# Attention scores and masks by halves of the array's rows, and another order at the group ends of a scan

**Profile.** One profiled execution on the slowest core, in us unless ns is written; L12 is line 12 of the kernel. 1 busy time (PEld: TensorE's weight loads), 2 busy tenths in 40 slices (PEclk: granted clock), 3 DMA queues, 4 the chain that ended last, 5 costly groups with the idle time before them and its releaser, 6 DMA issues. The chain is left out here.

```text
span 2544.4 us, 32506 instructions
## 1 busy us (share of the span) xinstructions
PE 2370.6 (93%) x12122; PEld 1828.5 (72%) x12122; DVE 1665.9 (65%) x2163; ACT 1314.6 (52%) x1902; POOL 1329.2 (52%) x875
## 2 busy tenths in 40 slices
PE   6997899999999999999999999999779986989986
PEld 5875688788788788778778778878668763555643
DVE  5555787687588588588578578678455525574424
ACT  3214576477477467467567567657423223325533
POOL 2221498598499489489579669759622210000000
PEclk9998899999999999999999999999889998999998
DMA  5321333233233233233223333323124302000001
GB/s 133 96 73 57 104 114 104 86 98 114 75 111 114 79 94 109 88 101 111 86 90 110 100 90 110 98 79 109 54 71 102 100 14 77 2 2 2 2 2 47
DMA packets 163260, 203.98 MB, mean 80 GB/s; under 512 B 24380, under 2 KB 86080, under 8 KB 162976
## 3 DMA queue, kind: packets, MB, share of 16 engines
q1 hardware_dynamic: 163104, 201.90, 26.2%
HBM read 198.37 MB, written 3.15 MB: 79 GB/s over the span
## 5 line engine op out<-in xcount | busy, mean ns | idle before, releaser
L1883 POOL TENSOR_TENSOR mamba_w_lo<-mamba_raw,mamba_w_hi 128x512 fp32r<-128x512 f32 x272 | 435.1, 1608 | 311.0 <-ACT mamba_w_hi L1711 311.0
L76 PE MATMUL psum<-mamba_hT_lo,mamba_w_hi 128*128 128x512 f32 x1152 | 461.9, 401 | 3.0 <-DVE mamba_bc L1974 3.0
L77 PE MATMUL psum<-mamba_hT_hi,mamba_w_hi 128*128 128x512 f32 x1152 | 456.2, 396 | 0.0
L78 PE MATMUL psum<-mamba_hT_hi,mamba_w_lo 128*128 128x512 f32 x1152 | 456.0, 396 | 0.0
L1902 POOL TENSOR_SCALAR mamba_L<-mamba_A,mamba_ts 128x256 f32<-128x256 f32 (+1 forms) x256 | 335.0, 1322 | 0.1
L2006 DVE TENSOR_TENSOR mamba_L<-mamba_L,mamba_cb 128x1536 f32<-128x1536 f32 x128 | 310.2, 2423 | 22.1 <-ACT mamba_L L1760 14.3
L1974 DVE SCALAR_TENSOR_TENSOR mamba_hid<-psum,mamba_cw,mamba_hid 128x1022 f32<-128x1022 f32 (+2 forms) x192 | 245.2, 1277 | 19.4 <-ACT mamba_hid L1718 14.9
L76 PEld LDWEIGHTS psum<-mamba_hT_lo,mamba_w_hi 128*128 128x128 f32 x1152 | 216.9, 188 | 53.3 <-DVE mamba_bc L1974 3.3
L78 PEld LDWEIGHTS psum<-mamba_hT_hi,mamba_w_lo 128*128 128x128 f32 x1152 | 216.9, 188 | 52.5
L77 PEld LDWEIGHTS psum<-mamba_hT_hi,mamba_w_hi 128*128 128x128 f32 x1152 | 217.1, 188 | 49.1
L2033 DVE SCALAR_TENSOR_TENSOR mamba_zs_lo<-mamba_z,mamba_dgn,mamba_zs_hi 128x512 fp32r<-128x512 f32 x128 | 117.2, 921 | 175.1 <-ACT mamba_zs_hi L1783 175.1
(11 more groups left out here) (278 smaller groups left out, 4988.9 us busy)
## 6 DMA issues: line engine op xcount, KB each, us to landing
mamba_A<-mamba_a_dram SPq DMA_DIRECT2D x128, 512.0 KB, 4.7
mamba_raw<-in_win SPq DMA_DIRECT2D x144, 256.0 KB, 2.6
mamba_raw<-in_wout SPq DMA_DIRECT2D x128, 256.0 KB, 2.6
mamba_Eb<-mamba_e_dram SPq DMA_DIRECT2D x128, 128.0 KB, 3.0
ffn_raw<-in_w SPq DMA_DIRECT2D x80, 128.0 KB, 3.6
ffn_scl<-in_s SPq DMA_DIRECT2D x80, 128.0 KB, 3.7
ffn_scl<-in_s SPq DMA_DIRECT2D x86, 64.0 KB, 2.3
ffn_raw<-in_w SPq DMA_DIRECT2D x20, 256.0 KB, 2.6
```

What stands on the lines that cost most here:

```text
L76: e.matmul(out, wh, ml, start=start, stop=False)
L77: e.matmul(out, wh, mh, start=False, stop=False)
L78: return e.matmul(out, wl, mh, start=False, stop=stop)
L1883: e.tensor_tensor(w.lo[:, k % NSPLIT, :], raw[:, k % NRAW, :], w.hi_read[:, k % NSPLIT, :], ALU.subtract).then_inc(s["w_lo"], 1)
```

**Starting point.**

| what | before |
|---|---|
| time, median of three | 2547.78 us |
| profiled execution, its time and its span | 2546.22 us, 2544.4 us |
| TensorE busy | 2370.6 us (93%) |
| VectorE, ScalarE, GpSimd busy | 1665.9, 1314.6, 1329.2 us |
| 2220 to 2260 us (scores of the first two blocks): TensorE, VectorE busy | 30.56, 35.62 of 40 us |
| 2340 to 2380 us (loop): TensorE, VectorE, ScalarE busy | 38.41, 17.05, 19.22 of 40 us |

**Computes.**

```python
# scan, per group of 1024 of the 8192 inner features
y = (Y_diag + Y_off) + D * hid
y = y * silu(gate)
y = y * rsqrt(mean(y * y, over the group) + EPS)
out = residual + einsum('bsd,od->bso', y * gnorm_w, out_proj_w)

# attention: 32 query heads of 16, 8 key heads, 512 tokens in a sequence
logits = einsum('bhqd,bhkd->bhqk', rope(q), rope(k)) / 4
logits = where(causal, logits, finfo.min)
out = softmax(logits) @ v @ Wo.T
```

**Change tried.** Attention: a score product takes only the 64 rows that hold its head, and two heads go one after the other to the two halves of the rows and to two banks. The mask by query is split into two matmuls of 64 rows for each head (an identity shifted by 64 columns selects which half of the queries is written), the mask by key into two of 64 rows and 64 of the 128 queries. `score_t` computes two heads at a time and signals once for both, and waits for all exponentials ahead of it. The masks are prepared at the start of the stage. Scan: the output product signals each of its four banks in its last part, VectorE reads each bank on its own signal, `turn_b` comes after the second part of the second sequence, and VectorE's masked and scaled products come ahead of the third low part.

```diff
                     for h in range(2):
-                        e.matmul(psum[:, 2 * (k % 2) + h, 0:n], qs[:, b, z, qt * P:(qt + 1) * P],
-                                 ks[:, b, 2 * (z // QPK) + h, 0:n], start=True, stop=False)
-                    for h in range(2):
-                        last = e.matmul(psum[:, 2 * (k % 2) + h, n - P:n], identr[:], maskr[:], start=False, stop=True)
+                        e.matmul(psum[:, 2 * (k % 2) + h, 0:n], qs[HALVES[h], b, z, qt * P:(qt + 1) * P],
+                                 ks[HALVES[h], b, 2 * (z // QPK) + h, 0:n], start=True, stop=False)
+                    for j in range(2):
+                        for h in range(2):
+                            last = e.matmul(psum[:, 2 * (k % 2) + h, n - P:n],
+                                            shifted[HALVES[h], P // 2 * (1 - j):P // 2 * (1 - j) + P],
+                                            halfm[HALVES[h], j, :], start=False, stop=j == 1)
...
-                def score_t(t, i):
+                def score_t(t, m):
...
-                    kv, k = 4 * j + i, 4 * t + i
-                    if k >= 2:
-                        e.wait_ge(exped, k - 1)
+                    k = 4 * t + 2 * m
+                    if k:
+                        e.wait_ge(exped, k)
...
-                    last = e.matmul(out, ks[:, b, kv, kt * P:(kt + 1) * P], q, start=True, stop=kt < qt)
-                    if kt == qt:
-                        last = e.matmul(out, maskr[:], identr[:, :].unsqueeze(1).to_broadcast([P, QPK, P]),
-                                        start=False, stop=True)
+                    for h in range(2):
+                        last = e.matmul(outs[h], ks[HALVES[h], b, 4 * j + 2 * m + h, kt * P:(kt + 1) * P],
+                                        qs[HALVES[h], b, z:z + QPK, qt * P:(qt + 1) * P], start=True, stop=kt < qt)
+                    for n in range(2 if kt == qt else 0):
+                        for h in range(2):
+                            last = e.matmul(outs[h][:, :, HALVES[n]], halfm[HALVES[h], n, :],
+                                            identr[HALVES[h], HALVES[h]].unsqueeze(1).to_broadcast([P // 2, QPK, P // 2]),
+                                            start=False, stop=n == 1)
...
-                    for i in range(4 if t < TQ else 0):
-                        score_t(t, i)
-                        for k in range(i * len(units) // 4, (i + 1) * len(units) // 4):
+                    for m in range(2 if t < TQ else 0):
+                        score_t(t, m)
+                        for k in range(m * len(units) // 2, (m + 1) * len(units) // 2):
                             score(*units[k])
...
-                    last.then_inc(s["out_used"], 1)
+                        if i == GT - 1:
+                            last.then_inc(s["out_done"], 1)
+                    if i < GT - 1:
+                        last.then_inc(s["out_used"], 1)
...
-                        turn_b(grp + 1)
                     for i in range(GT):
                         out_part(grp, 1, i)
+                        if more and i == 1:
+                            turn_b(grp + 1)
...
-                    e.wait_ge(s["out_used"], part(grp, p, GT - 1) + 1)
                     e.wait_ge(s["rstd_ready"], grp + 1)
                     e.wait_ge(s["resid"], NT)
                     for t in range(4):
                         n = p * 4 + t
+                        e.wait_ge(s["out_done"], 8 * grp + n + 1)
...
                     if more:
                         masked(grp + 1, 0)
+                    if more:
+                        products(2 * u + 2)
+                        masked(grp + 1, 1)
                     z_low(grp, 1, 2)
                     if more:
-                        products(2 * u + 2)
-                    z_low(grp, 1, 3)
-                    if more:
-                        masked(grp + 1, 1)
-                    z_low(grp, 1, 4)
-                    if more:
                         products(2 * u + 3)
-                    for i in range(5, GT):
+                    for i in range(3, GT):
                         z_low(grp, 1, i)
```

More of the change, by code:

```diff
@@ L842, in attention @@
     ROWS, ONE, SPARE = 32, AHD, 48
+    HALVES = (slice(0, P // 2), slice(P // 2, P))
     SCALE = AHD ** -0.5
@@ L854, in attention @@
         cos, sin, rot = c.sb("cos", [P, SEQ]), c.sb("sin", [P, SEQ]), c.sb("rot", [P, P])
-        cmask = c.sb("cmask", [P, P])
-        maskr, identr = c.sb("maskr", [P, P], F32R), c.sb("identr", [P, P], F32R)
+        hmask = c.sb("hmask", [P, 2, P])
+        identr = c.sb("identr", [P, P], F32R)
+        halfm = c.sb("halfm", [P, 2, P], F32R)
+        shifted = c.sb("shifted", [P, P + P // 2], F32R)
+        zeros = c.sb("zeros", [P, P + P // 2])
         sel = c.sb("sel", [P, 2, QPK + NKV, P], F32R)
-        w_in, sel_in, sel_cut, sel_ready, mask_ready = (c.sem(s) for s in (
-            "w_in", "sel_in", "sel_cut", "sel_ready", "mask_ready"))
+        w_in, sel_in, sel_cut, sel_ready, mask_ready, zeros_set = (c.sem(s) for s in (
+            "w_in", "sel_in", "sel_cut", "sel_ready", "mask_ready", "zeros_set"))
         with ExitStack() as pre:
@@ L865, in loads @@
                 e.dma_start(self_[:].rearrange("p a s n -> p (a s n)"), d["sel"]).then_inc(sel_in, 16)
-                e.dma_start(cmask[:], d["causal_add"]).then_inc(sel_in, 16)
+                for h in range(2):
+                    e.dma_start(hmask[HALVES[h]], d["causal_add"].rearrange("(n p) k -> p n k", n=2)
+                                ).then_inc(sel_in, 16)
                 for dst, src in ((wk, "wk"), (wq, "wq"), (wv, "wv"), (wo, "wo")):
@@ L872, in cut @@
             def cut(e):
-                e.wait_ge(sel_in, 32)
+                e.memset(zeros[:], 0.0).then_inc(zeros_set, 1)
+                e.wait_ge(sel_in, 48)
                 for half in range(2):
@@ L880, in convert @@
                 e.wait_ge(sel_cut, 2)
+                e.wait_ge(zeros_set, 1)
                 e.copy(sel[:].rearrange("p a s n -> p (a s n)"), self_[:].rearrange("p a s n -> p (a s n)")
                        ).then_inc(sel_ready, 1)
-                e.copy(maskr[:], cmask[:]).then_inc(mask_ready, 1)
+                e.copy(halfm[:], hmask[:]).then_inc(mask_ready, 1)
                 e.copy(identr[:], ident[:]).then_inc(mask_ready, 1)
+                e.copy(shifted[:], zeros[:]).then_inc(mask_ready, 1)
+                e.wait_ge(mask_ready, 3)
+                for h in HALVES:
+                    e.copy(shifted[h, P // 2:P], ident[h, h]).then_inc(mask_ready, 1)
                 e.wait_ge(sel_ready, 1)
@@ L1030, in turn_maxima @@
                     spare[0] = (m_lo, s + 1)
-                def score_t(t, i):
+                def score_t(t, m):
                     s, j, kt = QUADS[t]
                     b, qt = STEPS[s]
-                    kv, k = 4 * j + i, 4 * t + i
-                    if k >= 2:
-                        e.wait_ge(exped, k - 1)
-                    if i == 0 and (j, kt) == (0, 0):
+                    k = 4 * t + 2 * m
+                    if k:
+                        e.wait_ge(exped, k)
+                    if m == 0 and (j, kt) == (0, 0):
                         e.wait_ge(m_in[s % 2], 64 * (s // 2 + 1))
-                    q = qs[:, b, QPK * (kv // 2):QPK * (kv // 2 + 1), qt * P:(qt + 1) * P]
-                    out = ps[4 + k % 2].rearrange("p (h q) -> p h q", h=QPK)
-                    last = e.matmul(out, ks[:, b, kv, kt * P:(kt + 1) * P], q, start=True, stop=kt < qt)
-                    if kt == qt:
-                        last = e.matmul(out, maskr[:], identr[:, :].unsqueeze(1).to_broadcast([P, QPK, P]),
-                                        start=False, stop=True)
+                    z = QPK * (2 * j + m)
+                    outs = [ps[4 + h].rearrange("p (h q) -> p h q", h=QPK) for h in range(2)]
+                    for h in range(2):
+                        last = e.matmul(outs[h], ks[HALVES[h], b, 4 * j + 2 * m + h, kt * P:(kt + 1) * P],
+                                        qs[HALVES[h], b, z:z + QPK, qt * P:(qt + 1) * P], start=True, stop=kt < qt)
+                    for n in range(2 if kt == qt else 0):
+                        for h in range(2):
+                            last = e.matmul(outs[h][:, :, HALVES[n]], halfm[HALVES[h], n, :],
+                                            identr[HALVES[h], HALVES[h]].unsqueeze(1).to_broadcast([P // 2, QPK, P // 2]),
+                                            start=False, stop=n == 1)
                     last.then_inc(scored_t, 1)
@@ L1158, in exponential @@
                     k = 4 * t + i
-                    e.wait_ge(scored_t, k + 1)
+                    e.wait_ge(scored_t, k // 2 + 1)
                     if k >= NPT:
@@ L1370, in mamba @@
                  "sub_a", "sub_p", "exped", "m_ready", "state", "prev_ready", "y_done", "o_done", "skipped", "yo_ready",
```

(13 more changed lines are left out.)

**Outcome.** New time over old: 0.9951, so close to no change.

The kernel now takes 2535.88 us (median of six, 2528.76 to 2539.86) against 2547.22 us: ratio 0.9951, 95% interval 0.9941 to 0.9961. It is 11.3 us faster, a third of what was forecast.

What follows compares the result with a forecast made beforehand. The prediction took the kernel as bound by TensorE, 93% busy. Scan 14 us plus attention about 21 (39 saved, 18 given back) made 35 us off 2547.8: 2513 us, range 2496 to 2534.

Steps and rivals of the forecast that it cites:

- Attention: Score products and masks on half rows: 39 us saved less 18 us given back, about 21 us net.
- The scan: Scan's group ends: TensorE's waits of 12.1 and 6.6 us go away, 18.7 us, counted as 14.
- The discount for VectorE's longer row of work: Scan's group ends: VectorE's longer work before the third part may give some back, so 14 us counted of 18.7.
- The first scoring blocks: First 32 scoring units of attention: bound by VectorE's maximum, 1217 ns each, so halving TensorE's work brings nothing.
- Halves side by side: Attention: two row halves run together, saving 18 us on transposed scores, 18 on loop score products, about 3 on transposed masks.
- The wait for both banks: Attention loop: next pair waits for two exponentials, half covered by units between; 0.6 us in some 30 of 40 steps, 18 us.
- The rival in which halves run one after another: Attention: halves' weight loads or products serialise, doubled masks cost 36 and 9 us; about 2579 us; slower given 0.06.

**Why the prediction was right on the direction and wrong on the size.**

The main cause of the outcome, faster by 11.3 us, is the new order at the scan's group ends: with it alone, and attention as before, the kernel took 2520.07 us against 2546.95, 26.9 us off. Attention put 15.8 us back (2535.88 against 2520.07), though it was forecast to take 21 off. So the direction came out right by luck: attention went the other way, and with the 14 us that were forecast for the scan the kernel would have become about 2 us slower (15.8 less 14, an estimate).

- **The scan, forecast 14 us: right mechanism, under-sized.** TensorE's waits at the group ends, for VectorE's C·B products and its reads of the output banks (12.1 and 6.6 us in all), went away as said. The discount for VectorE's longer row of work was not needed: the wait of the output product for its low part fell too, from 13.0 to 10.0 us. At the scan's last read of the output product the kernel was 29.6 us ahead.
- **The first scoring blocks, forecast no gain: there was none, but a loss.** VectorE's maxima bound them, 1.22 us each. From the first maximum to the first exponential they took 41.4 us instead of 38.4, at a granted clock of 0.50 instead of 1.00; with whole rows in these blocks and halves in the scores by key alone the clock was 1.00 there and they took 38.2 us.
- **Halves side by side, forecast to save 39 us of TensorE's work: they do run side by side, but the loop got less of it.** TensorE's busy time in the loop fell by 16.3 us, from 183.50 to 167.22. In the 16 of its 40 steps (of four exponentials each) that ran at a granted clock of 1.00 it was 12.9 us less than with the new scan alone; at that rate the whole loop would have saved about 29 us, an estimate, so some 10 of the 39 were not there at full clock either. The rest goes with the clock, 0.90 on average in the loop: the weighing of v, whose work did not change, took 51.1 us over the stage instead of 42.6.
- **The wait for both banks, forecast to give back 18 us: the step that failed.** The sum took 0.6 us in some 30 of 40 steps, because the units placed between were to cover about half of the two exponentials. The trace has 41 such waits of 0.8 us, 33.0 us in all, and TensorE's time not busy in the loop rose by 31.7 us (12.0 to 43.7). Even in the 16 steps at a clock of 1.00 the wait took back all that the halves saved: 12.9 us less busy, 12.4 us more idle, 85.41 us in place of 85.90 with the new scan alone. So attention was even there, where the sum had it ahead. On whole rows, with the units of scores by query in two places of a step as in the change, two heads at a time cost 23.2 us by themselves (2543.32 against 2520.07); halves took only 7.4 us of that off again (2535.88).
- **The clock, for which the sum had no term, is the second miss.** The other 24 steps of the loop, at granted clocks of 0.62 to 0.91, took 125.47 us against 110.81 with the new scan alone. Over its six executions the change's time followed its mean clock: 2528.76 and 2531.28 us at 0.964, 2535.46 to 2539.86 us at 0.958 to 0.960.
- **The rival in which halves run one after another** did not come about: the scores by key fell from 71.5 to 44.5 us of busy time, and 512 half masks took 51.3 us where 256 whole ones took 44.7.

Behind the failed step: with a wait for each bank ScalarE's exponentials run four in a row, 2.27 us, and TensorE fills one bank while the other is read. With one wait for both, neither engine works while the other does, except for what other work lies between: exponentials run in twos, 1.08 us, with 0.6 to 0.9 us of nothing. Making TensorE's part shorter does not make ScalarE's shorter: its work in the loop stayed at 99.76 us (101.90 before) while TensorE's fell. The Trainium skill, TensorEngine Tiling (Array Packing), Performance Considerations, says that tiling speeds up TensorE but not the emptying of PSUM, which may become the bottleneck after a fourfold speedup; the trace agrees with the first half, at a smaller speedup.

With halves kept, but the scores by key one head at a time, each with its own wait, and the units between them in four places, the kernel took 2520.13 us. That is all 15.8 us back, but no more than with the new scan and whole rows (2520.07): TensorE's busy time in the loop was 13.1 us shorter than there, its idle time 11.1 us longer. So the halves brought nothing to the time even with own waits.

How the 15.8 us split is shown in part. With own waits and the units still in two places the kernel took 2529.57 us, 6.3 us less than the change; the units in four places gave the other 9.4. Those 6.3 us lie where the clock was higher: at equal clock the two kernels took the same time, to 0.07 us in four steps. Own waits leave TensorE less idle there, but it is busy longer, 75.9 us in the 16 steps at a clock of 1.00 instead of 68.2. How much the clock costs by itself, and whether the half rows or the longer idle time bring it down, was not tried and stays open.

**What to carry to other kernels.**

Putting two products side by side needs both of their banks empty at once, and one wait for both turns two buffers into one. Price that wait at each place where it comes, against what lies between and the reader's time there, before counting the saving: on whole rows it cost 0.55 us in each step of four exponentials, and on halves it took back all that they saved. Time saved on one engine counts only where that engine does not then wait for another. Look at the granted clock of the loop stretch by stretch, not only at its mean, and compare kernels where it is the same. Where a stage is split in tiles of the array, give neighbours the same shape, since a half-way change can cost more than it saves.

**What the runs showed of the hardware that was not expected.**

Mixing shapes: with halves in the scores by query alone the kernel took 2531.18 us, 11.1 us over whole rows everywhere, though TensorE stood idle no longer in the loop. The weight load of the first half product started 0.33 us after the whole-row product ahead, in place of together with it, and stood idle without a releaser 72 times in the loop, 22.9 us. The Trainium skill, TensorEngine Tiling (Array Packing), Key Properties, says that changing the tiling mode drains TensorE; the trace agrees, with these numbers.

The clock: in the scoring blocks ahead of the loop TensorE worked on half rows and was busy 25.89 of 30 us, and the granted clock there was 0.50 (1.2 GHz); with whole rows and pairs by key only it was busy 22.80 of 30 us at 1.00 (2.4 GHz):

```profile
2205.00:2235.00 30.00, 22.80 (x104) 17.06 (x103) 29.26 (x28) 0.26 (x1) 0.00 (x0) 1.00 0.01 2
```

With the scan alone, on whole rows too, it was 0.81 to 0.87 in part of that stretch, so the shape alone does not settle it. In the loop the same shows: with two heads at a time on whole rows TensorE was busy for 185.43 of 222.60 us at 0.99, and on halves for 167.22 of 210.90 us at 0.90. With halves and own waits it was busy for 171.60 of 194.70 us at 0.96.
